# First and second attention: softmax with one exponential per head on ScalarE, and no copy of the scores in the second

**Profiler page.** The page is one execution under the profiler, slowest core; times in us unless marked ns, Lnnn a source line. Parts: engine busy times, 40 slices in busy tenths (PEclk is TensorE's granted clock), DMA queues, the critical chain, the costliest instruction groups (busy, mean ns, idle before and its releaser), DMA issues.

```text
span 1728.1 us, 23483 instructions
## 1 busy us (share of the span) xinstructions
PE 1459.1 (84%) x7931; PEld 1105.5 (64%) x7932; DVE 1146.8 (66%) x2348; ACT 752.1 (44%) x1172; POOL 385.8 (22%) x255
## 2 busy tenths in 40 slices
PE   6788877999997789877997999998997976888555
PEld 6676756888876688765443555565665864778523
DVE  4688867655666598622665657657545656899786
ACT  2222224222222344421986886876882103322284
POOL 1244435322221355410010000000000000545302
PEclk9999988999999899988898899999998998999876
DMA  7421201000000200040000000000000010000001
GB/s 239 147 74 51 51 28 70 1 1 0 0 0 1 72 1 0 0 176 0 1 1 1 1 1 1 1 1 1 1 1 1 1 53 1 1 0 0 1 0 49
DMA packets 33380, 44.47 MB, mean 26 GB/s; under 512 B 11779, under 2 KB 29317, under 8 KB 30742
## 3 DMA queue, kind: packets, MB, share of 16 engines
q1 hardware_dynamic: 33302, 43.44, 7.5%
HBM read 41.34 MB, written 2.10 MB: 25 GB/s over the span
## 4 chain that ended last, share of the span: by engine, by line
PE 42%; issue 23%; DVE 21%; POOL 5%; ACT 5%; DMA 1%; DVEq 1%; POOLq 1%; SPq 0%; ACTq 0%
PE psum L272 7%; PE psum L273 6%; PE psum L274 6%; PE psum L1643 5%; PE psum L1692 4%; PE psum L1622 3%; POOL f_h_lo L1202 3%; DVE a_sm L734 2%; DVE a_sc L715 2%; PE psum L486 2%; PE psum L478 1%; PE psum L628 1%; POOL a_sc L839 1%; PE psum L1632 1%; PE psum L646 1%
## 5 line engine op out<-in xcount | busy, mean ns | idle before, releaser
L1740 ACT ACTIVATE a_ring<-a_fT,a_txt 128x512 f32<-128x512 f32 x306 | 194.1, 712 | 2.9 <-PE psum L1643 2.8
L1923 DVE TENSOR_SCALAR a_ring<-a_fT,a_txt 128x512 f32<-128x512 f32 x310 | 129.2, 483 | 94.0 <-PE psum L1643 93.7
L1643 PE MATMUL psum<-a_ring,a_wide 128*32 128x512 f32 x1232 | 155.0, 607 | 7.9 <-ACT a_ring L1740 4.4
L1733 ACT ACTIVATE a_ring<-a_ring 128x2048 f32<-128x2048 f32 (+1 forms) x80 | 147.2, 1854 | 30.4 <-DVE a_ring L1923 30.1
L784 ACT ACTIVATE a_pT<-psum 128x512 fp32r<-128x512 f32 (+1 forms) x144 | 65.7, 490 | 214.1 <-PE psum L628 213.9
L834 POOL TENSOR_TENSOR a_pr<-a_pr,a_rs 128x1232 f32<-128x1232 f32 x48 | 108.0, 2250 | 167.1 <-DVE a_rs L738 167.1
L1789 POOL TENSOR_TENSOR rstd<-ve,mhalf 128x4 f32<-128x4 f32 x12 | 12.8, 1069 | 561.8 <-DVE ve L1878 561.8
L839 POOL TENSOR_TENSOR a_sc<-a_sc,a_mx 128x1232 f32<-128x1232 f32 x48 | 108.7, 2265 | 63.1 <-DVE a_mx L718 55.8
L272 PE MATMUL psum<-a_A,a_lnT 128*128 (+2 forms) x288 | 117.3, 407 | 4.9 <-DVE a_lnT_lo L729 4.8
L1692 PE MATMUL psum<-f_wd,m_h 128*128 128x256 f32 x512 | 121.0, 379 | 0.3 <-DVE x L2003 0.2
L272 PE MATMUL psum<-a_VO,a_pT 128*128 (+1 forms) x320 | 94.5, 295 | 30.4 <-DVE a_pT_lo L682 29.8
(11 more groups left out here) (316 smaller groups left out, 3669.5 us busy)
## 6 DMA issues: line engine op xcount, KB each, us to landing
a_fs<-in_fside SPq DMA_DIRECT2D x8, 1232.0 KB, 6.3
a_mk<-in_mask SPq DMA_DIRECT2D x4, 616.0 KB, 9.0
a_wk<-in_a_Wk SPq DMA_DIRECT2D x2, 1024.0 KB, 4.9
a_wv<-in_a_Wv SPq DMA_DIRECT2D x2, 1024.0 KB, 6.8
a_wqT<-in_a_WqT SPq DMA_DIRECT2D x2, 1024.0 KB, 9.3
a_wo<-in_a_Wo SPq DMA_DIRECT2D x2, 1024.0 KB, 10.6
x<-in_x SPq DMA_DIRECT2D x2, 1024.0 KB, 13.9
f_wg<-in_f_wg SPq DMA_DIRECT2D x1, 2048.0 KB, 8.3
```

The costliest lines, as they stand in the source:

```text
L1643: ins = eng.matmul(bank(RHO)[32 * q:32 * q + 32], wide[:, e, 31 - r:63 - r], ring[i % RING][:, q, :], start=k == 0, stop=r == last and e = ...
L1733: eng.activation(to[:, 0:len(ts), :], to[:, 0:len(ts), :], ACT.Tanh).then_inc(tanh_done, 1)
L1740: ins = eng.activation(to[:, q, :], fT[c % 2][:, e, :], ACT.Tanh, bias=txt[:, e, col:col + 1])
L1923: ins = eng.tensor_scalar(ring[i % RING][:, q, :], fT[c % 2][:, e, :], txt[:, e, col:col + 1], None, ALU.add)
```

**Old kernel.**

- time, median of 3 runs: 1728.82 us (1728.63 to 1731.14)
- the profiled execution: 1729.87 us, span 1728.1 us
- busy over the span: PE 84%, DVE 66%, ACT 44%, POOL 22%
- first attention, 100 to 200 us, busy: PE 85.5 us, DVE 84.3, ACT 25.3, POOL 41.1; granted clock 0.91 and 0.92
- second attention, 600 to 700 us, busy: PE 91.0 us, DVE 88.9, ACT 46.4, POOL 53.6; granted clock 1.00
- maximum over 128x1232, DVE (L718, L697): 1.44, 1.42 us
- sum over 128x1232, DVE (L734): 1.43 us
- exponential over 128x1232, ACT (L813): 1.22 us
- GpSimd subtract (L839), multiply (L834) of 128x1232: 2.27, 2.25 us each

**Computes.**

```python
def attention_0(ln_x, ctx, weights, mask):      # 16 heads of 64; weights, mask: (2, 16, 1024, 77)
    att = q @ k.T / 8 * weights                 # q = ln_x Wq + bq, k = ctx Wk + bk, v = ctx Wv + bv
    att = where(mask, -inf, att)
    return softmax(att) @ v @ Wo + bo
def attention_1(ln_x, ctx):                     # 16 heads of 64, no biases, no mask
    return softmax(q @ k.T / 8) @ v @ Wo
x = x + attention_0(layernorm(x), ctx, ...)
x = x + ffn_0(layernorm(x)); x = x + attention_1(layernorm(x), ctx)
...
```

**Modification.**

- First and second attention: the scores are made negative by the folded scale, VectorE takes the minimum, and ScalarE takes exp(-score + minimum), one instruction of 77 elements for each of the 16 heads, with the minimum as bias and the sum of the head as a second output. The subtraction on GpSimd and the sum on VectorE are gone.
- The reciprocal moves on VectorE from before `low(2)` and `of_scores(2)` to after them.
- First attention: GpSimd turns the byte mask into a float mask `mf` (a new buffer), and VectorE adds that; ScalarE's exponentials lie in three groups between the copies of the transposed probabilities. GpSimd's loop is unrolled over all 16 tiles.
- Second attention: VectorE takes the minimum bank by bank out of PSUM, and ScalarE's exponentials read PSUM; a bank comes free when its exponentials are done. ScalarE's order is transposes 0, transposes 1, then the exponentials of banks 0 and 1, then the copy of the transposed rows.
- The third attention keeps its form.

```diff
...
         self.split_out = split_out
         self.name, self.dims, self.biased, self.fside, self.mask_value = name, dims, biased, fside, mask_value
         self.hd = dims // H
-        self.scale = float(self.hd) ** -0.5
+        self.by_head = fside or mask_value is None
+        self.direct = mask_value is None
+        self.scale = float(self.hd) ** -0.5 * (-1.0 if self.by_head else 1.0)
         self.nm = dims // P
         self.g = P // self.hd
         self.seg = self.g * S2
...
 
     for t in range(lead):
         body(t, t % step)
-    with eng.Fori(0, (n - lead) // step) as i:
-        for u in range(step):
-            body(i * step + (lead + u), (lead + u) % step)
-    for t in range(n, n + lead):
+    if n > lead:
+        with eng.Fori(0, (n - lead) // step) as i:
+            for u in range(step):
+                body(i * step + (lead + u), (lead + u) % step)
+    for t in range(n, n + min(lead, 6)):
         body(t, t % step)
 
 
...
                 pT_lo = [M(n + f"pT_lo{i}", [P, NR, P], F32R) for i in range(2)]
             else:
                 pT = [M2(n + f"pT{i}", [P, NR, P]) for i in range(2)]
+            if L.fside:
+                mf = [M(n + f"mf{i}", [P, HK]) for i in range(2)]
             mx = M(n + "mx", [P, 2, H])
             sm = M(n + "sm", [P, 2, H])
             rs = M(n + "rs", [P, 2, H])
 
-            NSC = 2 if L.fside else 1
+            NSC = 2 if L.fside else 3 if L.direct else 1
 
             def of_bank(g):
 
...
                         v = sc[i][:].rearrange("p (h k) -> p h k", k=S2)
                         if L.mask_value is None:
 
-                            if g == 2:
-                                eng.wait_ge(s["sc_freed"], 3 * (T0 + T) + 3)
-                                eng.tensor_reduce(mx[:, i, :], v, AX, ALU.max).then_inc(s["sc_steps"], 1)
+                            o, h0, h1 = BANKS[g]
+                            eng.wait_ge(s["sc_ready"], 3 * (T0 + T) + g + 1)
+                            eng.tensor_reduce(mx[:, i, h0:h1], of_bank(g), AX, ALU.min).then_inc(s["sc_steps"], 1)
                             return
                         o, h0, h1 = BANKS[g]
                         if g == 0:
                             if has_before(T, 2):
-                                eng.wait_ge(s["exp_done"], T0 + T - 1)
+                                eng.wait_ge(s["exp_done"], EX0 + T - 1)
                             if L.fside:
                                 eng.wait_ge(s["side_loaded"], 16 * (T // FT + 1))
                         eng.wait_ge(s["sc_ready"], 3 * (T0 + T) + g + 1)
...
                         if g == 2:
                             eng.wait_ge(s["sc_freed"], 3 * (T0 + T) + 3)
                             if L.fside:
-                                eng.wait_ge(s["masks_loaded"], 16 * (T // CT + 1))
-                                eng.scalar_tensor_tensor(out=v, in0=of_tile(mk, T, 0, H, CT), scalar=L.mask_value, in1=v,
-                                                         op0=ALU.mult, op1=ALU.add).then_inc(s["sc_steps"], 1)
+                                eng.wait_ge(s["mask_made"], T + 1)
+                                eng.tensor_tensor(sc[i][:], sc[i][:], mf[i][:], ALU.add).then_inc(s["sc_steps"], 1)
                                 eng.wait_ge(s["sc_steps"], SC0 + NSC * T + 1)
-                            eng.tensor_reduce(mx[:, i, :], v, AX, ALU.max).then_inc(s["sc_steps"], 1)
+                            eng.tensor_reduce(mx[:, i, :], v, AX, ALU.min if L.fside else ALU.max).then_inc(s["sc_steps"], 1)
 
                     of_scores(0)
                     low(0)
...
                             eng.wait_ge(s["sc_ready"], 3 * (T0 + T - 1))
                         eng.tensor_tensor(lnT_lo[i][:].rearrange("p a n -> p (a n)"), bank(7, 0, KT * P),
                                           lnT[i][:].rearrange("p a n -> p (a n)").bitcast(F32), ALU.subtract).then_inc(s["lnT_lo_taken"], 1)
-                    if live(t, 4, NT):
+                    if not L.by_head and live(t, 4, NT):
                         T, i = t - 4, u
-                        eng.wait_ge(s["exp_done"], T0 + T + 1)
+                        eng.wait_ge(s["exp_done"], EX0 + T + 1)
                         eng.tensor_reduce(sm[:, i, :], pr[i][:, 0:HK].rearrange("p (h k) -> p h k", k=S2), AX, ALU.add).then_inc(s["sum_steps"], 1)
                         eng.wait_ge(s["sum_steps"], 2 * (T0 + T) + 1)
                         if has_before(T, 2):
...
                         eng.reciprocal(rs[:, i, :], sm[:, i, :]).then_inc(s["sum_steps"], 1)
                     low(2)
                     of_scores(2)
+                    if L.by_head and live(t, 4, NT):
+                        T, i = t - 4, u
+                        if L.direct:
+                            eng.wait_ge(s["sc_freed"], 3 * (T0 + T) + 3)
+                        else:
+                            eng.wait_ge(s["exp_done"], EX0 + T + 1)
+                        if has_before(T, 2):
+                            eng.wait_ge(s["probs_done"], T0 + T - 1)
+                        eng.reciprocal(rs[:, i, :], sm[:, i, :]).then_inc(s["sum_steps"], 2)
                     if live(t, 6, NT):
                         T, i = t - 6, u
                         eng.wait_ge(s["out_ready"], T0 + T + 1)
...
                         T, i = t - 1, 1 - u
                         o, h0, h1 = BANKS[g]
                         if g == 0 and has_before(T, 2):
-                            eng.wait_ge(s["exp_done"], T0 + T - 1)
-                        eng.wait_ge(s["sc_ready"], 3 * (T0 + T) + g + 1)
-                        eng.activation(sc[i][:, h0 * S2:h1 * S2], psum[:, o:o + (h1 - h0) * S2], ACT.Copy).then_inc(s["sc_freed"], 1)
+                            eng.wait_ge(s["sum_steps"], 2 * (T0 + T - 1))
+                            eng.wait_ge(s["pT_ready"], 3 * (T0 + T - 1))
+                        eng.wait_ge(s["sc_steps"], SC0 + 3 * T + g + 1)
+                        for k in range(h0, h1):
+                            ins = eng.activation(pr[i][:, k * S2:(k + 1) * S2], psum[:, o + (k - h0) * S2:o + (k - h0 + 1) * S2], ACT.Exp,
+                                                 bias=mx[:, i, k:k + 1], scale=-1.0, accum_out=sm[:, i, k:k + 1])
+                        ins.then_inc(s["sc_freed"], 1)
+                    def exps(heads):
+                        if not L.fside or not live(t, 2, NT):
+                            return
+                        T, i = t - 2, u
+                        if heads[0] == 0:
+                            eng.wait_ge(s["sc_steps"], SC0 + NSC * (T + 1))
+                            if has_before(T, 2):
+                                eng.wait_ge(s["pT_ready"], 3 * (T0 + T - 1))
+                        for k in heads:
+                            at = slice(k * S2, (k + 1) * S2)
+                            ins = eng.activation(pr[i][:, at], sc[i][:, at], ACT.Exp, bias=mx[:, i, k:k + 1], scale=-1.0, accum_out=sm[:, i, k:k + 1])
+                        if heads[-1] == H - 1:
+                            ins.then_inc(s["exp_done"], 1)
+
+                    take_pT(0)
+                    exps(range(0, 5))
+                    take_pT(1)
+                    exps(range(5, 10))
                     take_scores(0)
-                    take_pT(0)
-                    take_pT(1)
                     take_scores(1)
                     if live(t, 0, NT):
                         T, i = t, u
...
                         if has_before(T, 2):
                             eng.wait_ge(s["sc_ready"], 3 * (T0 + T - 1))
                         eng.activation(lnT[i][:].rearrange("p a n -> p (a n)"), bank(7, 0, KT * P), ACT.Copy).then_inc(s["lnT_taken"], 1)
-                    if live(t, 2, NT):
+                    exps(range(10, H))
+                    if not L.by_head and live(t, 2, NT):
                         T, i = t - 2, u
-                        eng.wait_ge(s["shifted"], T0 + T + 1)
+                        eng.wait_ge(s["shifted"], SH0 + T + 1)
                         if has_before(T, 2):
                             eng.wait_ge(s["pT_ready"], 3 * (T0 + T - 1))
                         eng.activation(pr[i][:, 0:HK], sc[i][:], ACT.Exp).then_inc(s["exp_done"], 1)
...
                     eng.tensor_scalar(ma3[:], mk3[:], L.mask_value, 1.0, ALU.mult, ALU.mult).then_inc(s["mask_added"], 1)
 
                 def body(t, u):
+                    if L.fside and live(t, 2, NT):
+                        T, i = t - 2, u
+                        eng.wait_ge(s["masks_loaded"], 16 * (T // CT + 1))
+                        if has_before(T, 2):
+                            eng.wait_ge(s["sc_steps"], SC0 + NSC * (T - 1))
+                        eng.tensor_scalar(mf[i][:].rearrange("p (h k) -> p h k", k=S2), of_tile(mk, T, 0, H, CT), -L.mask_value, 1.0, ALU.mult, ALU.mult).then_inc(s["mask_made"], 1)
                     if live(t, 4, NT):
                         T, i = t - 4, u
```

(11 more changed lines are left out.)

**Effect.** The kernel now needs 3.9% more time.

| | before | after |
|---|---|---|
| time, median | 1729.98 us (1728.63 to 1733.12, 4 runs) | 1797.0 us (1795.86 to 1799.02, 4 runs) |
| ratio to before | | 1.0386, 95% interval 1.037 to 1.0401 |
| span of the profiled execution | 1728.1 us | 1797.1 us |
| first attention, starts of GpSimd's multiply, first and last tile | 69.9 and 243.3 us | 73.1 and 252.6 us |
| the same per tile (the difference by 15) | 11.56 us | 11.96 us |

The change made the kernel 67 us slower, past the end of the range. GpSimd's multiply by the reciprocals comes once in every tile and so gives the pace best. At its last start in the first attention the kernel after is 9.3 us late, at the first start in the second attention 14.0 us, at the last one there 69.1 us; in the third attention, which is not changed, the offset stays at 69 us.

The account below looks back on a forecast made before the run. VectorE's order of work, with TensorE close behind, bounded both attentions before; the change closes longer rings there. +8 us in the first and +3 us in the second make +11 us: 1740 us, between 1706 and 1776 us.

Parts of the forecast that it names:

- +8 us for the first attention: First attention, 16 tiles: the longer ring of 12.2 us, about 0.5 us a tile over before, adds 8 us.
- +3 us for the second: Second attention: a ring of 9.5 us a tile against 9.3 us before adds 3 us in all.
- transposes and their two copies 1.6, twelve exponentials, ...: 6.15 us and twelve exponentials: Second attention's ring, also copies 0.8, low part 0.5, minimum and reciprocal 0.9, multiply 2.35; 9.5 us a tile in all.
- The size of a small exponential: Second attention's ring: 0.28 us for 77 elements with a sum; at 0.35 us the ring is 10.35 us, +17 us.
- a ring of 12.2 us a tile: First attention: 6.4 us from scores(2) through product, mask, minimum, reciprocal and multiply, then 5.6 us from transposes to scores(2).
- The mean of 11.6 us: First attention before the change: time per tile from first to last use of the scores, (232.7 - 58.3)/15.
- the mask addition to 1.44 us as forecast: VectorE, first attention: the mask addition falls from a median of 2.68 us to about its least, 1.44 us.
- The reciprocal's place: First attention: the reciprocal behind the next tile's maximum closes a longer ring, 12.2 us, outweighing VectorE's freed 2.5 us per tile.

**Why the prediction was right about the side and wrong about the size.**

**The main cause.** The forecast was 1740 us, between 1706 and 1776 us, with +8 us for the first attention and +3 us for the second, and a chance of 0.55 that the kernel would be slower at all. It took 1797.0 us against 1730 us, and with the second attention left in its old form 1739.4 us, so the second attention alone costs 58 us. That comes from the order of ScalarE's work in the second attention's ring, the loop of waits from one tile to the next. Its exponentials write the probability buffer directly, must wait until the tile two before has been transposed out of it, and stand ahead of the copies that the rest of the tile needs. With those copies moved ahead of the exponentials, and nothing else changed, the kernel took 1729.7 us, as before the change (ratio 0.9995, 0.9985 to 1.0005). With the exponentials written to another buffer, so that ScalarE no longer waits for the older tile, it took 1748.2 us. The side was the likelier one of the forecast, but it came out by a cost that the forecast did not have.

**The step that failed: "transposes and their two copies 1.6, twelve exponentials, ...: 6.15 us and twelve exponentials".** This is the ring that was added up for the second attention, 9.5 us a tile. It let the exponentials begin when the copies of the first two groups of transposed probabilities end, with no wait for the buffer that they write. The diff has a wait for `pT_ready` ahead of bank 0, and it ends at the third group of transposes, in one tile after 2.58 us of idle time on ScalarE. I read the copies' place in ScalarE's order but not what buffer the exponentials write: the copy of the scores went to a buffer that nobody was reading by then, the exponentials go to one of two that TensorE still reads. The single exponential of before writes that buffer too, but stood one turn of the loop later, and between 590 and 700 us ScalarE never waited ahead of it. From one GpSimd multiply to the next the kernel without the wait took 9.72 us, and the sum, which has no such wait, gives 6.15 + 3.6 = 9.75 us with the 0.30 us that an exponential takes. The ring was summed rightly but for the wait. With it the mean was 12.81 us; the one tile with a granted clock of 1.00 throughout took 12.1 us, and two with 0.97 and 0.98 took 12.3 us, 2.4 to 2.6 us over the kernel without the wait. So, as an estimate from these tiles, the 3.7 us that a tile takes longer than before (12.81 against 9.13 us) are some 2.5 for the wait, 0.6 for the ring with the exponentials but without the wait, and 0.6 for a lower clock.

**A term that was missing: TensorE's clock.** Between 600 and 700 us the granted clock was 1.00 before and 0.87 after, where TensorE stands idle for 3.0 us in nearly every tile, until VectorE has the low part of the last transposed probabilities. A group of eight transposes took 1.09 us in one tile, at a granted clock of 1.00 (2.4 GHz), and 1.91 us in the one before, at 0.50 (1.2 GHz). In the middle of the stage most tiles took 12.9 to 13.5 us at a granted clock of 0.87 to 0.90, and those near the full clock 12.1 to 12.3. The 0.5 to 0.7 us by which the mean of 12.81 is over these make some 8 to 11 of the 55 us that arise from tile to tile in the second attention (estimate, times 15 tiles). In the two kernels with the wait or the order mended TensorE stood idle for 0.7 us at most at a time between 650 and 690 us, and its granted clock from 600 to 700 us was 1.00 again. So what the clock took away followed from the ring; no run changed the clock alone.

**The size of a small exponential.** I took 0.28 us for 77 elements with a sum, from a 128-wide copy. In the second attention they start 0.30 us apart, in the first 0.34 us. Each is two instructions in the profile, the exponential and a read of the accumulator. This miss is worth 12 x 0.02 = 0.24 us a tile, 4 us. The Trainium skill, ScalarE: Activation LUTs, section "What ACT_TABLE_LOAD costs", gives 280 ns and 0.833 ns per element for an activation whose bias comes from a tile, with 93 ns of overlap back to back; for 77 elements that is an estimate of 0.25 us. The measured 0.30 us has the accumulator read in it.

**The first attention: the right sum for the wrong reason.** The forecast was a ring of 12.2 us a tile through the minimum of the next tile, the reciprocal and the multiply, half a microsecond over before, and +8 us. With only the first attention changed the kernel took 1739.4 us against 1730.7 us (ratio 1.0048, 1.0031 to 1.0065), 8.7 us more. The ring is there, at 11.95 us a tile, close to the sum: between 100 and 240 us TensorE waited 1.6 us in each tile for GpSimd's multiply. But in the middle of the stage the kernel before was no faster: 11.8 and 12.4 us by turns. The mean of 11.6 us that I compared with has its fast first and last tiles in it. The change loses its microseconds in the first three tiles, which took 10.5 and 10.6 us from one multiply to the next before and 13.7 and 13.2 us after, behind a first multiply that starts 3.2 us later. Where before VectorE was busy with colliding instructions, a longer chain of waits now takes the same time: its busy time between 50 and 260 us fell from 165 to 124 us, and the mask addition to 1.44 us as forecast, with no gain. TensorE's granted clock between 100 and 200 us rose from 0.91 and 0.92 to 1.00, and that shortened the stage as little.

**The reciprocal's place.** The prediction blamed the reciprocal behind the next tile's minimum for the first attention's loss. With it put back ahead in that stage the kernel took 1791.3 us, 6 us less, where 20 were expected. The mask addition beside GpSimd's multiply took 3.06 us (median 3.16) in place of 1.44. That order swaps the wait for a collision. The Trainium skill, SBUF — State Buffer, section "Who interferes with whom", says that a VectorE instruction with both inputs in SBUF contends with a GpSimd instruction that reads SBUF, and that the later one blocks until the other is done. The trace agrees: in one tile the addition started at 190.38 us, the multiply ended at 192.14 us, and the addition ended at 193.44 us, 1.3 us after it, where alone it takes 1.44 us.

What stays open is why the first tiles of the first attention lose more than the later ones. TensorE was busy for 3.6 of the 10 us from 65 to 75 us, against 5.4 before, and its granted clock was 0.74 from 75 to 85 us, against 0.95, so its clock may have a part in it. The second of the slow tiles points that way: it took 13.2 us with a granted clock of 0.86 from 85 to 97 us, and 11.9 us at 1.00 in both kernels in which only the second attention was mended. That would be 1.3 us of the 9 (estimate); the other tiles are not separated from the longer chain by any run.

**What to carry to other kernels.**

When an operation is moved so that it writes a buffer directly, look at who still reads that buffer: a copy that looks like waste may be what lets its engine run ahead of a reader. In a pipeline over tiles, put on each engine the operations that other engines wait for first, and the long independent ones last; here the same 256 exponentials, against the second attention's old form, cost 58 us ahead of three copies and gained 10 us behind them (1797.0 and 1729.7 us against 1739.4). Add up the ring with all waits of the new order, buffer reuse included, before counting the busy time that a change takes away; and take the pace before from the middle of the stage, not from its ends.

**What the runs showed of the hardware that was not expected.**

- An exponential of 77 elements with a sum shows as two instructions in the profile, and its pace was the same in the changed kernel and in both with the second attention mended: 0.30 us from start to start out of PSUM, 0.34 us out of SBUF. Sixteen of them take 4.8 or 5.5 us, where one over 1232 elements took 1.22 us, 1.43 us of sum on VectorE not counted.
- VectorE's mask addition over two SBUF operands takes 1.44 us alone and 3.06 us when it starts 0.49 us after a GpSimd multiply that takes 2.25 us. The multiply keeps its 2.25 us.
- Idle time of TensorE came with a second price: in the stretch where it waited 3.0 us in nearly every tile the granted clock was 0.87, and eight transposes that take 1.09 us took 1.91 us in some tiles. In the two kernels in which the second attention was mended, where it waited 0.7 us at most at a time from 650 to 690 us, the granted clock was 1.00.
